# A new order in the head of a cross-attention kernel: loads, weight folds by halves, and the query in two parts

**Trace summary.** The page is one execution under the profiler, slowest core; times in us unless marked ns, Lnnn a source line. Parts: engine busy times, 40 slices in busy tenths (PEclk is TensorE's granted clock), DMA queues, the critical chain, the costliest instruction groups (busy, mean ns, idle before and its releaser), DMA issues.

```text
span 394.1 us, 6480 instructions
## 1 busy us (share of the span) xinstructions
PE 351.7 (89%) x2034; PEld 189.2 (48%) x2034; DVE 274.3 (70%) x475; ACT 199.5 (51%) x406; POOL 195.4 (50%) x154
## 2 busy tenths in 40 slices
PE   6493759698999989999999989989999999599996
PEld 6472423232433423444433435333334559499995
DVE  0352498269969959967978986996993566256765
ACT  2342845236746736646566554574575563234431
POOL 9100093485559869749929959763546420000000
PEclk9879799899999989999999999998999999899999
DMA  8986335940144441540641640632351703400000
GB/s 213 243 245 185 129 130 166 194 130 0 24 117 14 34 118 6 20 139 5 21 125 17 20 129 10 20 67 78 11 35 60 23 2 12 16 0 2 25 2 23
DMA packets 16350, 27.70 MB, mean 70 GB/s; under 512 B 5114, under 2 KB 11770, under 8 KB 16196
## 3 DMA queue, kind: packets, MB, share of 16 engines
q1 hardware_dynamic: 16324, 27.37, 38.1%
HBM read 17.99 MB, written 0.46 MB: 47 GB/s over the span
## 4 chain that ended last, share of the span: by engine, by line
PE 56%; DVE 16%; DMA 12%; issue 6%; SPq 5%; ACT 2%; POOL 2%; DVEq 0%; ACTq 0%; POOLq 0%
PE bank L951 15%; PE bank L1087 8%; PE bank L926 7%; PE bank L1058 6%; PE bank L1088 6%; DVE mx_part L643 5%; DMA cs<-in_sin 5%; PE bank L970 4%; DVE G L667 4%; PE bank L1072 4%; DMA Q_hi<-W 3%; DMA recip<-recip_row 2%; SPq L241 2%; DMA V<-roped 2%; PE bank L960 2%
## 5 line engine op out<-in xcount | busy, mean ns | idle before, releaser
L381 POOL TENSOR_TENSOR G<-G 125x448 f32<-125x448 f32 x96 | 126.0, 1336 | 54.9 <-ACT G L533 54.7
L533 ACT ACTIVATE G<-bank 125x448 f32<-125x448 f32 x192 | 101.5, 546 | 93.6 <-PE bank L1088 86.3
L643 DVE TENSOR_REDUCE mx_part<-bank 128x1 f32<-128x500 f32 x168 | 107.6, 670 | 38.6 <-PE bank L926 38.0
L951 PE MATMUL bank<-G,V 125*64 125x448 f32 x384 | 94.2, 570 | 1.6 <-ACT G L533 1.3
L926 PE MATMUL bank<-K_both,Q_hi 128*128 128x500 f16 x168 | 64.5, 384 | 16.4 <-DVE mx_part L643 11.8
L1087 PE MATMUL bank<-Q_hi,K_both 128*125 128x448 f16 (+1 forms) x192 | 71.8, 374 | 1.0 <-ACT G L533 1.0
L1088 PE MATMUL bank<-Q_lo,K_hi 128*125 128x448 f16 (+1 forms) x192 | 68.3, 356 | 0.0
L667 DVE TENSOR_TENSOR G<-G 125x448 f32<-125x448 f32 x64 | 54.9, 878 | 7.0 <-ACT G L533 7.0
L1087 PEld LDWEIGHTS bank<-Q_hi,K_both 128*125 128x125 f16 x192 | 26.3, 137 | 51.1 <-ACT G L533 32.4
L926 PEld LDWEIGHTS bank<-K_both,Q_hi 128*128 128x128 f16 (+1 forms) x168 | 16.4, 98 | 59.7 <-DVE mx_part L643 36.4
L356 POOL TENSOR_TENSOR roped<-kv,cs 125x768 f32<-125x768 f32 x7 | 12.7, 1809 | 65.4 <-DMA V<-roped 65.4
(11 more groups left out here) (110 smaller groups left out, 353.2 us busy)
## 6 DMA issues: line engine op xcount, KB each, us to landing
G<-in_w_exp SPq DMA_DIRECT2D x8, 768.0 KB, 8.5
kv<-in_ctx SPq DMA_DIRECT2D x8, 375.0 KB
V<-roped SPq DMA_DIRECT2D x8, 375.0 KB
W<-in_wq SPq DMA_DIRECT2D x4, 512.0 KB, 14.0
W<-in_wo SPq DMA_DIRECT2D x1, 2048.0 KB, 21.5
recip<-recip_row SPq DMA_DIRECT2D x16, 112.0 KB, 7.9
W<-in_kcq SPq DMA_DIRECT2D x2, 768.0 KB, 11.2
K_hi<-K_both SPq DMA_DIRECT2D x8, 187.5 KB, 9.0
```

Source lines behind the costliest of these rows:

```text
L381: nc.gpsimd.tensor_tensor(to, a, Pr[:, (2 * t + j) % RING, :], ALU.add).then_inc(pool_added, 1)
L533: nc.scalar.activation(Pr[:, k % RING, :], ST[k % 3][0:KP, 0:HALF], ACT.Exp, scale=1.0 / QS)\
L643: nc.vector.tensor_reduce(mx_part[:, r, q:q + 1], MX[(c + i) % 2][:, 0:MXC], X_AXIS, ALU.max).then_inc(mx_read, 1)
L951: last = nc.tensor.matmul(PV[64 * j:64 * j + 64, 0:HALF], V[c % 2][:, t, :], Pr[:, (2 * t + j) % RING, :], start=(t == 0), stop=(t == KT_N ...
```

**Timings so far.**

| what | before |
|---|---|
| time, median of 3 | 397.66 us (393.91 to 398.34) |
| profiled execution | 395.96 us, span 394.1 us, mean granted clock 0.964 |
| PE busy | 351.7 us (89%) |
| DVE busy | 274.3 us (70%) |
| ACT busy | 199.5 us (51%) |
| POOL busy | 195.4 us (50%) |
| chain that ended last | PE 56%, DVE 16%, DMA 12%, issue 6%, SPq 5% |

**Task.**

```
x: [8, 56, 256]    ctx: [8, 1500, 64]    16 heads, key size 128, latent 192, rank 64
h        = layernorm(x)
q_hk     = (h @ Wq.T).reshape(b, s, 16, 128)
q_big    = einsum('bshk,hkq->bshq', q_hk, w_kc_q)
kv_rope  = ctx * cos + rotate_half(ctx) * sin
q_r      = einsum('bshq,hqr->bhsr', q_big, W_qr)
k_r      = einsum('bld,hdr->bhlr', kv_rope, W_kr)
attn     = softmax(einsum('bhsr,bhlr->bhsl', q_r, k_r))
ctx_c    = einsum('bhsl,bld->bhsd', attn, kv_rope)
out      = einsum('bhsd,hkd->bshk', ctx_c, w_kc_kv).reshape(b, s, 2048) @ Wo.T
x = x + out
x = x + ffn(layernorm(x))       # one shared expert, 7 routed ones of which the top 3 count
```

**Patch.** The two rope tables and the context of batch 0 are loaded ahead of the query weights; the output weights and the context of batch 2 come behind the first copy of V, and the contexts of batches 3 to 7 behind the copies that spread the query. The fold stages run on pairs 0 to 3 and then on pairs 4 to 7, with ScalarE and VectorE sharing the copies of all five stages. The query is made in two parts: 112 columns for batches 0 and 1, by halves of the pairs, and 336 columns for batches 2 to 7, one pair behind each chunk from the seventh on; the last eight places behind chunks hold VF. The high part of batch 0 is copied by two ScalarE instructions a half and doubled by VectorE; its low part moves from VectorE to GpSimd, partly through a DMA. The number of chunks, matmul products and bytes loaded from memory stays the same.

```diff
+FIRST_ORDER = [0, 4, 1, 2, 3, 5, 6]
+HALVES = [range(0, PAIRS // 2), range(PAIRS // 2, PAIRS)]
+FOLDS = [(0, p) for p in range(PAIRS)]
+FOLDS += [(s, p) for part in HALVES for s in (1, 2) for p in part]
+FOLDS += [(s, p) for part in HALVES for s in (3, 4) for p in part]
+REST = BATCH - 2
...
+
+    return sum(f[1] % 2 == parity for f in FOLDS[:FOLDS.index((s, p)) + 1])
 
 
...
 
         banks = [es.enter_context(nc.psum_tensor(f"bank{i}", [128, 512], F32)) for i in range(8)]
         MX, ST, PV, AUX = banks[0:2], banks[2:5], banks[5], banks[6:8]
-        VF_BANKS = [banks[i] for i in (4, 5, 2, 3)]
+        VF_BANKS = [banks[i] for i in (2, 3, 4, 5)]
+        TWO_BANKS = banks[2:4]
+        REST_BANKS = banks[4:8]
+        Sh, Sl = (q.rearrange("p (b n s) -> p b n s", b=BATCH, n=PAIRS) for q in (stage_hi, stage_lo))
+        Qh, Ql = (q[:, :].rearrange("p (b j n s) -> p b j n s", b=BATCH, j=2, n=PAIRS) for q in (Q_hi, Q_lo))
+
+        def two(half):
+            return TWO_BANKS[half][:, 0:HALF].rearrange("p (n b s) -> p n b s", n=PAIRS // 2, b=2)
...
+            sp.dma_start(cs[:, 0, :], cos).then_inc(in_cs, 16)
+            sp.dma_start(cs[:, 1, :], sin).then_inc(in_cs, 16)
+            sp.dma_start(kv[0:KP, 0, :], ctx[0].rearrange("(p t) c -> p (t c)", p=KP)).then_inc(in_kv0, 16)
             for half, loaded in enumerate(in_wq):
...
-            sp.dma_start(kv[0:KP, 0, :], ctx[0].rearrange("(p t) c -> p (t c)", p=KP)).then_inc(in_kv0, 16)
-            sp.dma_start(cs[:, 0, :], cos).then_inc(in_cs, 16)
-            sp.dma_start(cs[:, 1, :], sin).then_inc(in_cs, 16)
             sp.dma_start(kv[0:KP, 1, :], ctx[1].rearrange("(p t) c -> p (t c)", p=KP)).then_inc(in_kv1, 16)
             sp.dma_start(Kckv, kckv).then_inc(in_vfold, 16)
-            sp.dma_start(WoT, wo).then_inc(in_vfold, 16)
...
             copy_v(0, 0)
-            for b in range(2, BATCH):
+            sp.dma_start(WoT, wo).then_inc(in_vfold, 16)
+            sp.dma_start(kv[0:KP, 2, :], ctx[2].rearrange("(p t) c -> p (t c)", p=KP)).then_inc(in_kv2, 16)
+
...
+            copy_k(0, 0)
+            sp.wait_ge(two_staged, 2)
+            for j in range(2):
+                for to in range(2):
+                    sp.dma_start(Qh[64 * to:64 * to + 64, 1, j], Sh[64 * j:64 * j + 64, 1]).then_inc(q1_spread, 16)
+            copy_v(0, 1)
+            sp.wait_ge(q0_lo_ready, 4)
+            sp.dma_start(Ql[0:64, 0, 1], Sl[64:128, 0]).then_inc(q0_lo_spread, 16)
+            sp.wait_ge(q1_lo_staged, 2)
+            for j in range(2):
+                sp.dma_start(Ql[0:64, 1, j], Sl[64 * j:64 * j + 64, 1]).then_inc(q1_spread, 16)
+            sp.wait_ge(q_staged, PAIRS)
+            for j in range(2):
+                for to in range(2):
+                    sp.dma_start(Qh[64 * to:64 * to + 64, 2:, j], Sh[64 * j:64 * j + 64, 2:]).then_inc(q_spread, 16)
+            sp.wait_ge(q_lo_staged, PAIRS)
+            for j in range(2):
+                sp.dma_start(Ql[0:64, 2:, j], Sl[64 * j:64 * j + 64, 2:]).then_inc(q_spread, 16)
+            for b in range(3, BATCH):
                 sp.dma_start(kv[0:KP, b, :], ctx[b].rearrange("(p t) c -> p (t c)", p=KP)).then_inc(in_kvs, 16)
             sp.dma_start(gw[:], gate_w).then_inc(in_gate, 16)
             sp.dma_start(gb[:], gate_b).then_inc(in_gate, 16)
             sp.dma_start(bi[:], biases).then_inc(in_gate, 16)
             sp.dma_start(bef[:], before).then_inc(in_gate, 16)
...
-            sp.wait_ge(q_staged, PAIRS)
-            for of, spread in ((slice(0, 1), q1_spread), (slice(1, BATCH - 1), q_spread)):
-                for j in range(2):
-                    for to in range(2):
-                        sp.dma_start(Qh[64 * to:64 * to + 64, of, j], Sh[64 * j:64 * j + 64, of]).then_inc(spread, 16)
-            sp.wait_ge(q_lo_staged, PAIRS)
-            for j in range(2):
-                sp.dma_start(Ql[0:64, :, j], Sl[64 * j:64 * j + 64]).then_inc(q_spread, 16)
-            sp.wait_ge(q1_spread, 4 * 16)
+            sp.wait_ge(q1_spread, 6 * 16)
             sp.wait_ge(q_spread, 6 * 16)
             sp.wait_ge(vf_ready, PAIRS)
...
+            def low_two(half):
+
+                pool.wait_ge(q0_hi_ready, 2 * (half + 1))
+                pool.wait_ge(q0_hi_twin, 2 * (half + 1))
+                pool.wait_ge(two_staged, half + 1)
+                part = HALVES[half]
+                part = slice(part[0], part[-1] + 1)
+                if half == 1:
+                    pool.wait_ge(rope_ready, 2)
+                for j, to in ((0, Ql[0:64, 0, 0, part]), (1, Sl[64:128, 0, part])):
+                    own = slice(64 * j, 64 * j + 64)
+                    nc.gpsimd.tensor_tensor(to, stage_two[own, part, 0], Qh[own, 0, j, part], ALU.subtract).then_inc(q0_lo_ready, 1)
+                pool.wait_ge(q0_lo_ready, 2 * (half + 1))
+                nc.gpsimd.tensor_tensor(Sl[:, 1, part], stage_two[:, part, 1], Sh[:, 1, part], ALU.subtract).then_inc(q1_lo_staged, 1)
+
+            def low_rest(p):
+                pool.wait_ge(q_staged, p + 1)
+                nc.gpsimd.tensor_tensor(Sl[:, 2:, p], stage_q[:, p], Sh[:, 2:, p], ALU.subtract).then_inc(q_lo_staged, 1)
+
+            low_two(0)
             pool.wait_ge(in_cs, 32)
             pool.wait_ge(in_kv1, 16)
             rope(0, 1)
-            for p in range(PAIRS):
-                pool.wait_ge(q_staged, p + 1)
-                part = slice(SEQ * p, SEQ * p + SEQ)
-                hi, lo, q = (v.rearrange("q (b n) -> q b n", b=BATCH)[:, 1:, part] for v in (stage_hi, stage_lo, stage_q))
-                nc.gpsimd.tensor_tensor(lo, q, hi, ALU.subtract).then_inc(q_lo_staged, 1)
+            low_two(1)
+            for p in range(4):
+                low_rest(p)
             low(0, 1)
-            pool.wait_ge(in_kvs, 16 * (BATCH - 2))
+            for p in range(4, PAIRS):
+                low_rest(p)
+            pool.wait_ge(in_kv2, 16)
...
             def body(n, c):
+                if c == 1:
+                    pool.wait_ge(in_kvs, 16 * (BATCH - 3))
...
+            def fold(s, p):
+
+                act.wait_ge(fold_made, FOLDS.index((s, p)) + 1)
...
+            def spread_two(half):
+
+                act.wait_ge(two_made, half + 1)
+                part = HALVES[half]
+                part = slice(part[0], part[-1] + 1)
+                for j in range(2):
+                    copy(Qh[0:64, 0, j, part], two(half)[64 * j:64 * j + 64, :, 0], scale=QS).then_inc(q0_hi_ready, 1)
+                copy(stage_two[:, part], two(half), scale=QS)
+                copy(Sh[:, 1, part], two(half)[:, :, 1], scale=QS).then_inc(two_staged, 1)
...
+            k_hi(0, 0)
+            for half, part in enumerate(HALVES):
+                for s in (3, 4):
+                    for p in part[0::2]:
+                        fold(s, p)
+                if half == 0:
+                    kt(0, 0, 0)
+                spread_two(half)
             for p in range(PAIRS):
                 act.wait_ge(q_made, p + 1)
-                of = banks[2 + p % 6]
-                for j in range(2):
-                    for to in range(2):
-                        last = copy(Q_hi[64 * to:64 * to + 64, HALF * j + SEQ * p:HALF * j + SEQ * p + SEQ],
-                                    of[64 * j:64 * j + 64, 0:SEQ], scale=QS)
-                last.then_inc(q0_hi_ready, 1)
-                q, hi = (v.rearrange("q (b n) -> q b n", b=BATCH)[:, :, SEQ * p:SEQ * p + SEQ] for v in (stage_q, stage_hi))
-                of = of[:, 0:TOK].rearrange("q (b s) -> q b s", b=BATCH)
-                copy(q, of, scale=QS).then_inc(q_copied, 1)
-                copy(hi[:, 1:], of[:, 1:], scale=QS).then_inc(q_staged, 1)
-                if p == KT_AFTER:
-                    for i in range(2):
-                        kt(0, 0, i)
-            k_hi(0, 1)
+                copy(stage_q[:, p], rest(p), scale=QS)
+                copy(Sh[:, 2:, p], rest(p), scale=QS).then_inc(q_staged, 1)
+                if p == 6:
+                    k_hi(0, 1)
             for p in range(PAIRS):
                 act.wait_ge(vf_made, p + 1)
                 copy(VF[:, p], VF_BANKS[p % 4][:, 0:DM]).then_inc(vf_ready, 1)
...
+            def first_row(i):
+                reduce_chunk(0, 0, i, MXQ * FIRST_ORDER[i // MXQ] + i % MXQ)
+
+            def spread_two(half):
+
+                part = HALVES[half]
+                part = slice(part[0], part[-1] + 1)
+                for j in range(2):
+                    dve.wait_ge(q0_hi_ready, 2 * half + j + 1)
+                    nc.vector.tensor_copy(Qh[64:128, 0, j, part], Qh[0:64, 0, j, part]).then_inc(q0_hi_twin, 1)
...
+            for s in (3, 4):
+                for p in HALVES[0][1::2]:
+                    fold(s, p)
+            dve.wait_ge(kt_made, 2)
+            nc.vector.tensor_copy(K_both[0][:, 6:12, :],
+                                  AUX[1][:, :].bitcast(F16).rearrange("p (t k) -> p t k", k=128)[:, 0:6, 0:KP]).then_inc(kt_ready, 1)
+            spread_two(0)
```

(276 more changed lines are left out.)

34 lines of the change are left out of this document (16 added, 18 removed).

**Outcome.** The kernel now needs 0.89% more time.

The changed kernel takes 398.57 us (median of 20 runs, 396.78 to 401.7), the kernel before 395.23 us in the runs beside it (median of 20, 393.32 to 398.34). The ratio is 1.0089, with a 95% interval of 1.0067 to 1.0111: slower by about 0.9%.

The account below looks back on a forecast made before the run. The prediction took the head to be bound by loads and a serial hand-over. It summed 3.5 us kept at expert 0's landing and 1.5 to 2 us of less catching up to about 5.5 us off 397.66: 392 us, range 386 to 399.

Parts of the forecast that it names:

- faster by over 1%: Whole kernel: the likeliest outcome class of the forecast, given a chance of 0.57.
- The sum: Whole kernel: about 5.5 us off 397.66, near 392 us.
- the first chunk would come near 39 us: Head: query weights no longer load in front of the tables, so the first chunk comes 7 us earlier.
- the stop of 3.85 us for the query of batch 1: Body 0: the query is sent long before it is read, which takes out the 3.85 us.
- step 10 would then wait for expert 0: Body 0, ScalarE: the 10 us gained at step 3 is mostly lost waiting for these weights; 3.5 us are kept.
- the landing of expert 0: Before step 10 of body 0: weights estimated to land near 85 us instead of 88.63, keeping 3.5 us.
- the bytes are the same: Load queue: same bytes, five context loads now behind the query spread, expert 0 behind them, still landing near 85 us.
- The strongest way to the other side: Load queue: late contexts hold expert 0 to about 92 us, moving everything behind it; 400.5 us, no chance of its own.
- within 1%: Whole kernel: outcome class for a time within 1% of the kernel before, chance 0.31.
- less to catch up on VectorE and GpSimd: Body 0: rope of batch 2 is done earlier, leaving these engines less work, for 1.5 to 2 us more.
- body 0 begin near 64 us: End of the head: body 0 starts 6 us earlier than its 69.93 us.
- eight rounds of a chunk and a 336-column product: Head before body 0: 336-column query matmuls pace eight chunks at about 1.2 us each.

**Why the prediction was wrong.**

**The outcome and its cause.** The kernel became 0.9% slower, 398.57 against 395.23 us, because contexts 3 to 7 are now loaded behind the copies that spread the query and ahead of expert 0's weights. ScalarE copies these weights at step 10 of the first body, and the whole body hangs on it. It waits 12.15 us there, until 90.60 us, where the kernel before waited 2.14 us, until 88.63. With expert 0's load moved ahead of those five contexts (and the waits on the spread with it, from SyncE to VectorE), the wait is gone and the kernel takes 386.93 us, 0.980 of the kernel before in the runs beside it. With the late contexts alone put into the kernel before, that one takes 405.02 us, and the wait is 15.99 us.

**The forecast** was 392 us, with a range of 386 to 399, and faster by over 1% as likeliest. The measured time lies inside the range and on the other side of the kernel before. The sum started from 397.66 us, the median of three runs; from 395.23, that of twenty, it would have given about 390, so the better start makes the miss larger.

**Right: where the gain would be made and where it would stop.** The prediction said that the first chunk would come near 39 us, that the stop of 3.85 us for the query of batch 1 would go, and that step 10 would then wait for expert 0. The first chunk came at 38.02, the stop is gone, and expert 0 is what is waited for.

**The step that failed: the landing of expert 0, said to be 85 us.** It landed at 90.6. The prediction worked out no sum for that moment. It argued only that the bytes are the same and that the few engines that carry the contexts are busy for most of the head, as if a queue with the same bytes would be through a little sooner in any order. They are not busy all the time: the contexts wait in program order for the last piece of the spread, which is issued at 64.65 us, and from 50 to 60 us the DMAs now move 71 GB/s where they moved 140, from 55 to 60 only 4. That what is not moved there is missing at 90 us is borne out by the new head with the contexts issued early: there expert 0 was in place by 86.6 us at the latest, and ScalarE did not wait for it. The strongest way to the other side was named with this very mechanism, a landing near 92 us and a time of 400.5; its landing was 1.4 us off. It got no chance of its own: 400.5 is 0.7% above 397.66, so it lay in the class "within 1%", which had 0.31 and is where the measured 0.9% lies too.

**The term beside it, 1.5 to 2 us for less to catch up on VectorE and GpSimd, did not show either.** From the weight copy to the copy of V that ends body 0 the kernel before took 17.0 us (88.63 to 105.63), the changed one 17.5 us (90.60 to 108.10).

**It is the contexts, not the length of the issue queue.** With expert 0 issued ahead of the four small gate tables but behind the contexts, it is issued 4.15 us sooner and lands no sooner (17.7 us from issue to landing instead of 12.2, and the same wait, 12.17 us), and the time is 398.36 us. While hardly anything but contexts moves, from 72 to 76 us, the DMA share is 0.32 at 129 GB/s, where the same kernel moved 245 GB/s between 80 and 84 us, with expert 0 on the way. The Trainium skill, page "DMA: Bandwidth & Descriptors", section "Why a DMA increments its semaphore by 16 and not by 1", says that a transfer is cut over the largest number of engines, up to 16, that divides the outermost size of both its sides. For 125 partitions I work out 5 of 16 from it, an estimated share of 0.31: the trace agrees, with 0.32. By the same page of the Trainium skill, section "Queues, rings and completion order", each engine takes its descriptors in ring order; the landing that did not move with the issue agrees with that.

**The second step that was too high: what the new head gives.** The prediction had body 0 begin near 64 us; it began at 67.43. The term that was mis-sized is the stretch from the seventh chunk to the last query product: eight rounds of a chunk and a 336-column product were put at 1.2 us each, and the trace has 1.95 and 2.42 us for the first two and 1.34 us for each of the other six, 46.66 to 59.08 us, 12.4 us in place of 9.6. The first two ran at a granted clock of 0.69 and 0.54, after TensorE had stood 2.58 us for VectorE; 1.7 us of the 2.8 too many are theirs (1.95 and 2.42 against 1.34 twice), and 1.1 us is the round itself, 1.34 against 1.2 eight times. From 50 to 60 us TensorE is busy for 10.00 of 10 us. The lead at the first chunk was an earlier start of part of the same work, and TensorE had to do the rest between chunks. With expert 0 loaded first, the old head takes 387.2 us and the new one 386.98 on the same chip: the lead of 6.9 us at the first chunk is 1.1 us at the first exp, and no difference is shown in the time, though four runs of each leave room for two or three microseconds. Most of what the changed kernel had won by step 10, 8 us, was won by the order of the loads: the old head with late contexts reached the end of that step at 79.6 us, the new one at 78.4, the kernel before at 86.5.

**Not seen: the price of the pause itself.** The wait leaves TensorE with nothing to do from 81 to 91.7 us. The granted clock is 0.61 and 0.50 in that stretch, the lower of its two levels (1.2 of 2.4 GHz) being reached by 88 us, and it is still 0.50 from 91 to 95 us, when there is work again: four value products take 1.76 us at 91.72 and 0.97 us at 95.58. The kernel before has a smaller piece of this, a clock of 0.64 from 76 to 80 us behind its stop of 3.85 us. No run took this part out by itself, so how much of the loss it is stays open; body 0 ended 2.5 us later than before, though the weights had landed only 2 us later.

**Putting the contexts back is no cure either.** With contexts 3 to 7 issued early again, ahead of the new head's copies, expert 0 is not waited for, but the low part of batch 0's query lands 12.0 us after its issue and body 0 begins at 73.42 us instead of 67.43: 396.06 us. My expectation of 390 to 393 us for that run was wrong for the same reason as the prediction: I followed one transfer and left out who stands behind the load that is moved. Of the four orders run with the new head (expert 0 behind contexts and tables, between them, ahead of both, and the contexts ahead of the copies) only one keeps both starts free: small copies, expert 0, then the contexts.

**What to carry to other kernels.**

When loads are moved back in a queue, list what is issued behind them and find, for each, the instruction that needs it first. An engine that executes in order turns one late load, needed for side work, into a stop of the main loop. Equal bytes do not mean an equal finish: look whether the DMAs stay busy in the stretch from which the loads were taken, and order a queue by the time of first need. An earlier first result is worth only what is left of it at the end of the stretch; where one engine is busy throughout, test the new order against the old with everything else equal.

**What the runs showed of the hardware.**

Context loads, of 125 partitions, move slowly by themselves, about 129 GB/s at a DMA share of 0.32, and the 768 KB of expert weights issued behind five of them did not land sooner for being issued sooner: 12.2 us and 17.7 us after issue, with the same wait of 12.2 us on ScalarE, though the one was issued 4.15 us before the other. Ahead of the contexts they landed 8.0 us after issue. It does not hold for all that stands behind: of the tables issued in between, two of 6 to 7 KB landed 5.2 and 3.8 us after issue. I had expected slow contexts, but not that the moment of issue would be worth nothing to the weights behind them.
